# Two waits moved at the block boundary of an LSTM with a low-rank adapter

**Trace summary.** How to read it: one execution, slowest core, us unless ns; L and a number is a source line. 1 busy time by engine, 2 the same in 40 slices (tenths; PEclk the granted TensorE clock), 3 DMA queues, 4 the chain that set the end, 5 groups by cost and what they waited for, 6 DMA issues and landing times.

```text
span 616.9 us, 33976 instructions
## 1 busy us (share of the span) xinstructions
PE 600.0 (97%) x14120; PEld 439.0 (71%) x14120; DVE 473.0 (77%) x2543; ACT 375.9 (61%) x2158; POOL 38.6 (6%) x77
## 2 busy tenths in 40 slices
PE   8699999999999999999999999999999999999997
PEld 5565555777777777777777777777777777777886
DVE  3576667888888888888888888888888888888772
ACT  2365555666666666666666666666666666666662
POOL 3000000000000000000000000000000000000000
PEclk9799999999999999999999999999999999999999
DMA  5884630233333113323221233322113323221201
GB/s 161 229 209 157 182 46 15 35 46 55 55 55 54 33 33 49 54 55 54 55 38 37 39 54 55 54 55 44 37 32 55 55 55 55 49 39 25 47 21 35
DMA packets 31499, 38.74 MB, mean 63 GB/s; under 512 B 3632, under 2 KB 29536, under 8 KB 30321
## 3 DMA queue, kind: packets, MB, share of 16 engines
q1 hardware_dynamic: 31282, 36.51, 29.8%
q0 software_dynamic: 64, 0.07, 0.0%
HBM read 15.59 MB, written 4.19 MB: 32 GB/s over the span
## 4 chain that ended last, share of the span: by engine, by line
PE 94%; DVE 2%; DMA 1%; issue 1%; ACT 0%; SPq 0%; ACTq 0%
PE z L696 36%; PE x_bank L494 18%; PE z_o L696 9%; PE aux L520 8%; PE out_bank L543 6%; PE out_bank L625 3%; PE aux L505 3%; PE aux L472 2%; PE out_bank L575 2%; PE aux L527 2%; PE out_bank L564 1%; PE x_bank L564 1%; DMA seed<-proj 1%; PE x_bank L520 1%; DVE z L833 0%
## 5 line engine op out<-in xcount | busy, mean ns | idle before, releaser
L696 PE MATMUL z<-wh,h_t 128*16 128x96 f32 x8160 | 236.5, 249 | 3.4 <-DVE h_t L853 2.0
L696 PEld LDWEIGHTS z<-wh,h_t 128*16 128x16 f32 x8160 | 154.0, 96 | 120.0 <-DVE h_t L853 86.5
L833 DVE STREAM_TRANSPOSE z<-z 128x96 f32<-128x96 f32 x512 | 151.4, 298 | 83.5 <-PE z L696 64.0
L413 ACT ACTIVATE gates<-z 128x48 f32<-128x48 f32 x512 | 107.2, 209 | 127.4 <-DVE z L833 127.3
L494 PE MATMUL x_bank<-wx,x_t 128*128 128x256 f32 x512 | 156.2, 393 | 0.5 <-ACT x_t L331 0.5
L337 ACT ACTIVATE z<-seed 128x96 f32<-128x96 f32 x512 | 127.7, 250 | 5.9 <-DMA seed<-proj 5.8
L696 PE MATMUL z_o<-wh,h_t 128*16 128x64 f32 x4080 | 104.1, 219 | 0.4 <-issue 0.4
L843 DVE SCALAR_TENSOR_TENSOR prod<-gates 128x32 f32<-128x32 f32 x512 | 97.6, 191 | 1.2 <-ACT gates L413 0.3
L341 ACT ACTIVATE z_o<-seed 128x64 f32<-128x64 f32 x256 | 58.3, 228 | 60.5 <-DVE h_t L853 60.5
L848 DVE SCALAR_TENSOR_TENSOR gates<-prod 128x16 f32<-128x16 f32 x512 | 84.3, 165 | 8.7
L494 PEld LDWEIGHTS x_bank<-wx,x_t 128*128 128x128 f32 x512 | 80.7, 195 | 6.4 <-issue 1.5
(11 more groups left out here) (114 smaller groups left out, 440.6 us busy)
## 6 DMA issues: line engine op xcount, KB each, us to landing
seed<-proj SPq DMA_DIRECT2D x128, 128.0 KB, 4.2
w<-in_L_cond_W SPq DMA_DIRECT2D x4, 2048.0 KB, 10.2
x_nat<-in_x SPq DMA_DIRECT2D x32, 128.0 KB, 4.3
out<-y_nat SPq DMA_DIRECT2D x32, 128.0 KB, 4.0
wx<-in_L_cond_Wx SPq DMA_DIRECT2D x2, 512.0 KB, 6.1
wh<-in_L_cond_Wh SPq DMA_DIRECT2D x2, 256.0 KB, 7.0
wh<-in_L_cond_Wh SPq DMA_DIRECT2D x1, 512.0 KB, 6.4
w<-in_L_cond_W SPq DMA_DIRECT2D x1, 256.0 KB, 4.5
```

The costliest lines, as they stand in the source:

```text
L413: act.activation(gates[s % 2][m][:, 0:3 * B].rearrange("p (g b) -> p g b", b=B), zt[m].rearrange("p (g c) -> p g c", c=C)[:, :, 0:B], ACT. ...
L696: ins = pe.matmul(dst, h_prev[:, kc, :], rhs, start=False, stop=(kc == 1), skip_group_check=True)
L833: dve.transpose(zt[m], z_bank[m][:, 0:GC]).then_inc(turned[m], 1)
```

**Old kernel.**

| what | us |
|---|---|
| time, median of 3 runs (616.36 to 618.73) | 617.69 |
| profiled execution, its own time | 618.71 |
| its span | 616.9 |
| TensorE busy | 600.0 (97%) |
| VectorE busy | 473.0 (77%) |
| ScalarE busy | 375.9 (61%) |
| GpSimd busy | 38.6 (6%) |
| the projection's evacuation on VectorE (line 766), mean of one, 128 times | 0.421 |
| seed copy to a gate bank on ScalarE (line 337), mean of one, 512 times | 0.250 |
| VectorE idle ahead of the turns (line 833), ended by TensorE, in sum | 64.0 |

**Reference program.**

```python
# LSTM over T = 256 steps, batch 16, D = H = 256, float32
xz = einsum('ntd,dk->ntk', x, Wx) + b
def step((h, c), xz_t):
    ai, af, ao, ag = split(xz_t + h @ Wh, 4, axis=1)
    c = sigmoid(af) * c + sigmoid(ai) * tanh(ag)
    h = sigmoid(ao) * tanh(c)
    return (h, c), h
x = x + hs                         # h0 = cond, c0 = 0
# adapter: per-sample low-rank weights a1, b1, a2, b2 from cond (layernorm, W1, gelu, W2)
mid = gelu(x @ base_down + (x @ a2) @ b2.T)
out = x + mid @ base_up.T + a1-part((b1 @ mid))
```

**Patch.** On ScalarE, the wait for the next block's seed tile in step 7 moves from ahead of the gates of half 0 to behind them, directly ahead of the seed copy. On VectorE, the wait for GpSimd's sum (needed from block 2 on) moves from step 0 of a block to the block before: ahead of the last projection evacuation in step 7, and in the last two blocks ahead of `mask_v` in step 4. It waits for the same count as before.

```diff
-                    if s == TB - 1 and more:
-                        act.wait_ge(seed_loaded[ahead.par], (ahead.turn + 1) * (16 * NQ))
                     gates_of(0)
                     if more:
+                        if s == TB - 1:
+                            act.wait_ge(seed_loaded[ahead.par], (ahead.turn + 1) * (16 * NQ))
                         seed_bank(ahead.par, s_next, 0)
                     gates_of(1)
...
+            def h_free(k):
+
+                dve.wait_ge(xp_ready, k.k * 2 - 2)
+
             def one_block(k, front):
                 a, e, f, done = follower(k), early(k), k.plus(2), follower(k.plus(-1))
                 for s in range(TB):
                     n = k.k * TB + (s + 1)
-                    if s == 0 and k.at_least(2):
-                        dve.wait_ge(xp_ready, k.k * 2 - 2)
                     turn(0, n)
                     turn(1, n)
...
                     if s == 4 and a:
+                        if not front:
+                            h_free(k.plus(1))
                         mask_v(a)
...
                     if front and k.at_least(1) and s in EVACUATE_AT:
+                        if s == EVACUATE_AT[-1]:
+                            h_free(k.plus(1))
                         evacuate_projection(f, EVACUATE_AT.index(s))
```

**Estimate beforehand.** The prediction took the latency of the serial LSTM loop as the bound. 31 seed waits at 0.05 us plus 30 hidden-state waits at 0.06 us, 3.35 us, took 617.69 to about 614.4, stated as 614.5 us, range 613.0 to 617.2.

**After the run.** About level: a run takes 0.49% less time than it did.

The changed kernel took 614.63 us (median of 6 runs, 613.66 to 615.29) beside 617.67 us before (6 runs, 616.36 to 618.73): ratio 0.9951, 95% interval 0.9937 to 0.9965. That is 3.04 us, or 0.49%, less. The span of the profiled execution went from 616.9 to 613.5 us, at the same granted clock (0.994 of full speed).

What follows compares the result with a forecast made beforehand.

Steps and rivals of the forecast that it cites:

- The loop's latency is the bound, not TensorE's queue: 256 serial LSTM steps: the recurrence's latency bounds the kernel; if TensorE's queue set the pace, no change, 617.7 us.
- Both moved waits were satisfied long before: ScalarE's seed wait and VectorE's wait for GpSimd: both are for things that are ready long before.
- 0.05 us in 31 steps 7 and 0.06 us in 30 steps 0: Savings claimed: 31 seed waits on ScalarE, 1.55 us, and 30 waits on VectorE, 1.80 us; 3.35 us together.
- So a second wait costs 0.05 to 0.06 us each time: Ahead of step 7's gates and step 0's turn: a second wait, even satisfied, costs 0.05 to 0.06 us.
- The last evacuation gets two waits and hides 0.07 us: VectorE's last projection evacuation: with two waits it still ends early enough ahead of the next turn to hide 0.07 us.
- The last boundaries may give less: Last block boundaries: more TensorE work may shrink the gain, so 614.5 us was said instead of about 614.4.

**Why the prediction was right, and where its reason was off.**

**The main cause.** Before the change, the wait that really blocks (ScalarE's for the turn in step 7, VectorE's for TensorE in step 0) was written behind another, long satisfied wait. In the built program it therefore stood on an instruction of its own, and the gates or the transpose began 0.06 to 0.07 us later than with the blocking wait on the instruction itself. The two engines lie in the loop that sets the pace, so both delays went into the time: 2.26 us in step 7 and 2.27 us in step 0 as the usual value instead of 2.21 us. The change moves the satisfied waits away and so gives the blocking ones back to their instructions, 614.63 us for 617.67 us. With 256 satisfied waits added to the changed kernel, ahead of VectorE's wait for TensorE in the source, it took 628.65 us; with the same 256 behind that wait, 613.80 us. With the order of the two waits swapped at their old places, and nothing moved, the kernel took 614.92 us for 618.48 us, the same gain.

The Trainium skill, page "Perfetto Trace Analysis", section "DVE / Act Engine Instruction (TENSOR_ADD, Activation, etc)", describes that such an instruction is pushed into a wait queue and waits for its semaphores there, while the sequencer already goes on to the next one. The traces agree with that: an instruction that carries the blocking wait starts 0.65 us behind the hidden product, one that has to come after a separate blocking wait 0.72 to 0.73 us. The Trainium skill, page "Perfetto Trace Analysis", section "Identifying Dependency Chains", says that "instructions waiting on multiple engines may have EventSemaphore instructions inserted prior to the instruction with additional wait conditions". The counts of instructions agree with that: 256 added second waits gave 256 more, and of the 33976 before, 31 went with the seed wait moved alone (33945), one came with VectorE's moved alone (33977: 30 out, 31 in), and both moved gave 33946. The traces' records of these instructions divide the delay: the separate blocking wait starts 0.66 us behind the hidden product and lasts 0.02 us, and the transpose begins 0.05 us behind its end. What happens in these 0.05 us no run here shows.

Point by point:

- *The loop's latency is the bound, not TensorE's queue, though TensorE is 97% busy.* Right from block 4 on: 0.07 us taken out of VectorE's part shortened a step by 0.06 us and 0.06 us out of ScalarE's by 0.05 us, and a delay of 0.07 us ahead of VectorE's first turn in all 256 steps lengthened the kernel by 14.0 us. It does not hold everywhere. In blocks 1 to 3 most steps took 2.55 us before and after, and the change gave 0.07 us there in all.
- *Both moved waits were satisfied long before.* Right: GpSimd's sum was 17.4 us old at the turn that waited for it.
- *0.05 us in 31 steps 7 and 0.06 us in 30 steps 0, 3.35 us in all, 614.5 us with an allowance.* (617.69 less 3.35 is 614.3; the prediction wrote 614.4 ahead of the allowance.) Both sizes held: the usual interval fell from 2.26 to 2.21 us in step 7 and from 2.27 to 2.21 us in step 0, and the time by 3.04 us in the medians. The count was too high: the stretch up to block 5, with 5 of these steps 7 and 4 of these steps 0, gave 0.3 us where it puts 0.5. In the profiled executions the span fell by 3.4 us, but up to 0.5 us of that come from single long intervals, which the trace before has more of; that this comes so near 3.35 is partly luck. The two parts taken alone lay off by a few tenths each, inside the noise: with the seed-tile wait moved alone the kernel gained 1.97 us where 1.55 was expected, with VectorE's moved alone 1.55 us for 1.80.
- *"So a second wait costs 0.05 to 0.06 us each time, even satisfied, in front of an instruction that really waits."* This step failed. It took the number of waits for the cause. Had the number been the cause, 256 added waits would have cost the same in either order, but they took the kernel to 628.65 us ahead of the blocking ones and to 613.80 us behind them. A second wait was free when it was written behind the one that blocks. The prediction came out all the same, because the change takes the satisfied wait away from the blocking one, and by either reason that place gets 0.05 to 0.06 us back.
- *The last evacuation gets two waits and hides 0.07 us.* There was nothing to hide: after the change the evacuation with two satisfied waits starts 0.11 us behind the hidden product (317.54 to 317.65), and in step 5, with one, 0.11 us as well (313.12 to 313.23).
- *The last boundaries may give less, for TensorE has more work there.* It was the first ones that gave less. At the last, from block 30 to 31, the turn came 0.73 us behind the hidden product before (586.39 to 587.12) and 0.65 us after (583.75 to 584.40).

**What to carry to other kernels.**

Where an engine's instruction on the critical loop has two waits, look which of them blocks and write that one first, and see in the built program that it stays on the instruction; the satisfied one may then stay where it is, and need not be moved. This was shown for transposes on VectorE and activations on ScalarE. The sign in a trace is a step that is a constant 0.05 to 0.07 us longer than its neighbours with the same instructions, at a place where the source has one wait more. It is small, but in a serial loop it counts once per pass: 61 places were worth 3 us of 617, 256 places 14 us.

**What the runs showed that was not expected.**

An additional wait, an instruction of its own, cost nothing measurable 256 times over in a loop whose latency sets the time (613.80 us in 2 runs with them, 614.63 us in 6 without), as long as the blocking wait stayed on the instruction that it holds back. The order of two lines of source that wait for the same two things was worth 14.9 us.
